# The tail of a small vision tower in two passes: all four MLPs, then four interleaved channel attentions

### What is the reference?

```python
h = tokens(x)                                   # sin/cos features times W, [4, 513, 192] with the class row
y = layernorm(h)
# attention block (8 heads), then its MLP, exact gelu:
x1 = attention(rmsnorm(y)) + y
h = h + x1 + gelu(rmsnorm(x1) @ w1 + b1) @ w2 + b2      # w1 192x384, w2 384x192
# channel attention: 12 heads of 16 channels, softmax over channels
z = layernorm(h)
Q, K, V = split(z @ W1_w + W1_b, 3)
w = softmax(q.T @ k / sqrt(513))                # 16 x 16 per head
out = (w @ v).reshape(B, N, 192) @ W2_w + W2_b  # [heads, channels, tokens] read as [tokens, features]
x = layernorm_global(out + z)                   # one mean and variance over all images
x = layernorm_global(moe_top2(x) + x)
return h + x
```

### What does the change do?

The tail's order is rewritten in two passes. In the first, TensorE runs the MLPs of all four images one after another; in the second, the four channel chains run interleaved. For that, z and its statistics exist per image, gram, keys, weights and mix twice, and each image's chain has a bank of its own (3, 2, 0, 1), the last three of which the MLP has used before. The square roots before z are taken for images 0 to 2 together and for image 3 apart. The mixed values of both halves now use one pair of banks (4, 5) and both halves of the last flip the other (6, 7), each half waiting for the copy out of the half before it. The squares of image 3 move from VectorE to ScalarE. VectorE's stream is put in the same order as the two others.

```diff
-        z_tok = sb("z_tok", [128, 2, 4, DA])
+        stats4, mv4 = sb("stats4", [128, B, 4, 6]), sb("mv4", [128, B, 4, 2])
+        root4, inv4 = sb("root4", [128, B, 4]), sb("inv4", [128, B, 4])
+        z_tok = sb("z_tok", [128, B, 4, DA])
...
-        gram, keys = sb("gram", [DC + 1, 2, DA]), sb("keys", [DC + 1, 2, D])
-        weights, least, total, inv_w = sb("weights", [DC, 2, DC]), sb("least", [DC, 2]), sb("total", [DC, 2]), sb("inv_w", [DC, 2])
-        weightsT, mix, mix_bias = sb("weightsT", [DC, 2, DC]), sb("mix", [128, 2, 2, DC]), sb("mix_bias", [DC, 2])
+        gram, keys = sb("gram", [DC + 1, 2, 2, DA]), sb("keys", [DC + 1, 2, 2, D])
+        weights, least, total, inv_w = sb("weights", [DC, 2, 2, DC]), sb("least", [DC, 2, 2]), sb("total", [DC, 2, 2]), sb("inv_w", [DC, 2, 2])
+        weightsT, mix, mix_bias = sb("weightsT", [DC, 2, 2, DC]), sb("mix", [128, 2, 2, 2, DC]), sb("mix_bias", [DC, 2, 2])
...
+        CHAINS = (3, 2, 0, 1)
...
             def gram_of(b):
                 pe.wait_ge(z_ready, b * 4 + 4)
                 for k in range(2):
-                    out = bank[CHAIN][0:DC + k, DA * k:DA * k + DA]
+                    out = bank[CHAINS[b]][0:DC + k, DA * k:DA * k + DA]
                     for m in range(4):
-                        pe.matmul(out, z_tok[:, b % 2, m, block_rows(k)], z_tok[:, b % 2, m, :], start=m == 0, stop=False)
+                        pe.matmul(out, z_tok[:, b, m, block_rows(k)], z_tok[:, b, m, :], start=m == 0, stop=False)
                     mm = pe.matmul(out, c_mask[:, b, block_rows(k)], c_z[:, :], start=False, stop=True)
                 mm.then_inc(gram_done, 1)
...
-            def mixed_values(b):
+            def mixed_values(b, c):
                 pe.wait_ge(mixed_out, b + 1)
                 pe.wait_ge(z_out_a, b + 1)
                 pe.wait_ge(z_out_d, b + 1)
-                for c, pair in enumerate((P0, P1)):
-                    for w in range(2):
-                        for k in range(2):
-                            mm = pe.matmul(bank[pair[w]][0:DC, 0:HALF], mix[:, k, c, :], zT[:, k, b, HALF * w:HALF * w + HALF],
-                                           start=k == 0, stop=k == 1)
-                    mm.then_inc(o_done, 1)
-
-            def flip3(b, pairs):
+                if b or c:
+                    pe.wait_ge(o_out, 2 * b + c)
+                for w in range(2):
+                    for k in range(2):
+                        mm = pe.matmul(bank[P0[w]][0:DC, 0:HALF], mix[:, b % 2, k, c, :], zT[:, k, b, HALF * w:HALF * w + HALF],
+                                       start=k == 0, stop=k == 1)
+                mm.then_inc(o_done, 1)
+
+            def flip3(b, c):
                 pe.wait_ge(loaded[b], 32)
-                for c, pair in enumerate(pairs):
-                    for m in range(4):
-                        pe.transpose(bank[pair[m // 2]][0:DC, 128 * (m % 2):128 * (m % 2) + 128], rows[:, b, m, DC * c:DC * c + DC], s.ident[:, :])
-                    pe.transpose(bank[pair[1]][0:DC, 256:257], last_row[:, b, DC * c:DC * c + DC], s.ident[0:1, 0:1]).then_inc(flipped3, 1)
+                if c:
+                    pe.wait_ge(flipped_out_a, b + 1)
+                elif b:
+                    pe.wait_ge(flipped_out_d, b)
+                for m in range(4):
+                    pe.transpose(bank[P1[m // 2]][0:DC, 128 * (m % 2):128 * (m % 2) + 128], rows[:, b, m, DC * c:DC * c + DC], s.ident[:, :])
+                pe.transpose(bank[P1[1]][0:DC, 256:257], last_row[:, b, DC * c:DC * c + DC], s.ident[0:1, 0:1]).then_inc(flipped3, 1)
...
             cls_down()
+            pe.wait_ge(x_lo, 4)
+            flip1(2)
             up(1, 1)
+            pe.wait_ge(added_h, 2)
+            down(1, 0)
+            up(2, 0)
+            pe.wait_ge(added_h, 3)
+            down(1, 1)
+            pe.wait_ge(x_lo, 6)
+            flip1(3)
+            up(2, 1)
+            pe.wait_ge(added_h, 4)
+            down(2, 0)
+            up(3, 0)
+            pe.wait_ge(added_h, 5)
+            down(2, 1)
+            up(3, 1)
+            pe.wait_ge(added_h, 6)
+            down(3, 0)
+            pe.wait_ge(added_h, 7)
+            down(3, 1)
+
             pe.wait_ge(c_added, 1)
             cls_flip2()
             flip2(0)
-            pe.wait_ge(added_h, 2)
-            down(1, 0)
             pe.wait_ge(chan_in, 16 * 5)
             pe.wait_ge(c_z_out, 2)
             gram_of(0)
-            pe.wait_ge(x_lo, 4)
-            flip1(2)
-            keys_of(0)
-            pe.wait_ge(added_h, 3)
-            down(1, 1)
-            gates_of(0)
-            up(2, 0)
-            up(2, 1)
-            turn(0)
             pe.wait_ge(z_out_a, 1)
             pe.wait_ge(z_out_d, 1)
             flip2(1)
-            mix_of(0)
-            pe.wait_ge(added_h, 4)
-            down(2, 0)
-            pe.wait_ge(mixed_out, 1)
+            keys_of(0)
+            pe.wait_ge(added_h, 2 * B)
             gram_of(1)
-            pe.wait_ge(x_lo, 6)
+            gates_of(0)
             pe.wait_ge(z_out_a, 2)
             pe.wait_ge(z_out_d, 2)
-            mixed_values(0)
-            pe.wait_ge(added_h, 5)
-            down(2, 1)
+            flip2(2)
             keys_of(1)
-            pe.wait_ge(o_out, 1)
-            flip1(3)
+            pe.wait_ge(gelu_done, 2 * B * MC)
+            gram_of(2)
+            turn(0)
             gates_of(1)
-            up(3, 0)
-            up(3, 1)
-            turn(1)
-            pe.wait_ge(o_out, 2)
-            flip2(2)
-            mix_of(1)
-            pe.wait_ge(added_h, 6)
-            down(3, 0)
-            pe.wait_ge(mixed_out, 2)
-            gram_of(2)
-            pe.wait_ge(x_lo, 8)
+            mix_of(0)
+            keys_of(2)
+            pe.wait_ge(x_lo, 2 * B)
+            mixed_values(0, 0)
             pe.wait_ge(z_out_a, 3)
             pe.wait_ge(z_out_d, 3)
-            mixed_values(1)
-            pe.wait_ge(added_h, 7)
-            down(3, 1)
-            keys_of(2)
-            pe.wait_ge(o_out, 4)
-            flip3(0, (P0, P1))
+            flip2(3)
+            turn(1)
+            mixed_values(0, 1)
+            mix_of(1)
+            gram_of(3)
+            mixed_values(1, 0)
             gates_of(2)
-            pe.wait_ge(gelu_done, 2 * B * MC)
-            result(0, 0, UP)
+            keys_of(3)
+            mixed_values(1, 1)
             turn(2)
-            flip2(3)
-            mix_of(2)
-            pe.wait_ge(mixed_out, 3)
-            gram_of(3)
-            pe.wait_ge(added, 1)
-            result(0, 1, UP)
             pe.wait_ge(z_out_a, 4)
             pe.wait_ge(z_out_d, 4)
-            mixed_values(2)
-            keys_of(3)
-            pe.wait_ge(o_out, 6)
-            flip3(1, (P0, P1))
+            flip3(0, 0)
+            mix_of(2)
+            flip3(0, 1)
+            mixed_values(2, 0)
             gates_of(3)
+            pe.wait_ge(consts_set, 11)
+            result(0, 0, (2, 3))
+            mixed_values(2, 1)
+            turn(3)
+            pe.wait_ge(added, 1)
+            result(0, 1, (2, 3))
+            mix_of(3)
+            flip3(1, 0)
+            mixed_values(3, 0)
+            flip3(1, 1)
+            mixed_values(3, 1)
             pe.wait_ge(added, 2)
-            result(1, 0, UP)
-            turn(3)
+            result(1, 0, (2, 3))
+            pe.wait_ge(mixed_out, 4)
+            result(1, 1, (0, 1))
+            flip3(2, 0)
+            flip3(2, 1)
             pe.wait_ge(added, 3)
-            result(1, 1, UP)
-            mix_of(3)
-            pe.wait_ge(mixed_out, 4)
-            mixed_values(3)
-            pe.wait_ge(added_h, 2 * B)
+            result(2, 0, (2, 3))
             pe.wait_ge(added, 4)
-            flip3(2, ((DOWN, CHAIN), UP))
-            pe.wait_ge(o_out, 8)
-            result(2, 0, P0)
-            result(2, 1, P1)
-            flip3(3, ((DOWN, CHAIN), UP))
+            result(2, 1, (0, 1))
+            flip3(3, 0)
+            flip3(3, 1)
             pe.wait_ge(added, 5)
-            result(3, 0, P0)
+            result(3, 0, (2, 3))
             pe.wait_ge(added, 6)
-            result(3, 1, P1)
+            result(3, 1, (0, 1))
...
-            def take_roots4(b):
-                act.wait_ge(aggregated4, b * 4 + 4)
-                act.activation(root4[:, :], mv4[:, :, 1], ACT.Sqrt, bias=eps[:, :]).then_inc(rooted4, 1)
+            def take_roots4(b0, b1):
+                act.wait_ge(aggregated4, 4 * b1)
+                act.activation(root4[:, b0:b1, :], mv4[:, b0:b1, :, 1], ACT.Sqrt, bias=eps[:, :]).then_inc(rooted4, 1)
...
             act.wait_ge(consts_set, 1)
-            square(0)
+            square(0, yn)
+            act.wait_ge(squared_a, 4)
+            take_roots(0, 1)
             act.wait_ge(c_out, 1)
             act.activation(c_junk[:, :], c_y[:, :], ACT.Square, accum_out=c_ssq[:, :]).then_inc(c_squared, 1)
-            act.wait_ge(squared_a, 4)
-            act.wait_ge(squared_d, 4)
```

(183 more changed lines are left out.)

74 lines of the change are left out of this document (14 added, 60 removed).

### What did one profiled run look like?

How to read it: one execution, slowest core, us unless ns; L and a number is a source line. 1 busy time by engine, 2 the same in 40 slices (tenths; PEclk the granted TensorE clock), 3 DMA queues, 4 the chain that set the end, 5 groups by cost and what they waited for, 6 DMA issues and landing times. The chain is left out here.

```text
span 1050.0 us, 20047 instructions
## 1 busy us (share of the span) xinstructions
PE 919.6 (88%) x6459; PEld 805.8 (77%) x6459; DVE 722.6 (69%) x1700; ACT 663.3 (63%) x1226; POOL 142.0 (14%) x204
## 2 busy tenths in 40 slices
PE   5999999999988897889788978897878996699996
PEld 5899999999976776667667766775767875699993
DVE  7899979989543875487548754875654324688764
ACT  5767757758525876698668866885544321776761
POOL 1000000000010333033403440343200000000000
PEclk9999999999978999999999999899788979799996
DMA  8002101099704783468346834682301111433101
GB/s 259 22 21 94 36 31 35 20 142 138 113 25 142 230 244 82 123 215 252 85 121 208 252 92 122 213 255 58 102 1 31 31 31 31 139 126 105 55 1 61
DMA packets 83798, 114.06 MB, mean 109 GB/s; under 512 B 12271, under 2 KB 44476, under 8 KB 83724
## 3 DMA queue, kind: packets, MB, share of 16 engines
q1 hardware_dynamic: 83724, 113.18, 39.9%
HBM read 62.31 MB, written 47.67 MB: 105 GB/s over the span
## 5 line engine op out<-in xcount | busy, mean ns | idle before, releaser
L400 PE MATMUL psum<-w,feat 128*128 128x192 f32 x960 | 168.6, 331 | 13.8 <-ACT feat L330 10.2
L400 PEld LDWEIGHTS psum<-w,feat 128*128 128x128 f32 x960 | 157.1, 192 | 14.6 <-issue 10.2
L615 POOL TENSOR_SCALAR a_scores<-a_scores,a_inv 112x514 f32<-112x514 f32 (+1 forms) x160 | 112.9, 707 | 290.1 <-DVE a_inv L964 289.7
L949 DVE CUSTOM_DVE_ANT_0 a_scores<-psum,a_bias 112x514 f32<-112x514 f32 (+1 forms) x160 | 109.7, 688 | 48.8 <-PE psum L688 42.2
L837 ACT ACTIVATE a_scores<-a_scores,a_least 112x514 f32<-112x514 f32 (+1 forms) x160 | 116.6, 729 | 13.8 <-DVE a_least L949 13.1
L418 PE MATMUL psum<-w_parts,parts 128*128 128x384 f32 x368 | 112.9, 371 | 3.3 <-DVE parts L232 2.8
L701 PE MATMUL psum<-ident,a_scores 112*112 112x112 f32 (+1 forms) x800 | 102.6, 260 | 13.8 <-DVE a_probsT L959 8.4
L330 ACT ACTIVATE feat<-turn 128x1024 f32<-128x1024 f32 (+1 forms) x60 | 58.4, 974 | 85.3 <-DVE turn L215 52.6
L688 PE MATMUL psum<-a_kh,a_q 128*112 128x258 f32 (+1 forms) x320 | 101.6, 338 | 7.1 <-DVE a_q L919 4.2
L701 PEld LDWEIGHTS psum<-ident,a_scores 112*112 112x112 f32 (+1 forms) x800 | 77.9, 137 | 35.2 <-POOL a_scores L615 17.9
L642 PE MATMUL psum<-h1T,place 96*128 (+3 forms) x320 | 86.2, 408 | 13.3 <-DVEq L912 6.9
(11 more groups left out here) (284 smaller groups left out, 1848.5 us busy)
## 6 DMA issues: line engine op xcount, KB each, us to landing
shear<-a_pos SPq DMA_DIRECT2D x128, 224.9 KB, 3.8
a_bias<-shear SPq DMA_DIRECT2D x128, 224.4 KB, 3.9
shear<-zero SPq DMA_DIRECT2D x20, 448.9 KB, 17.7
e_fc<-in_e_fc_dram SPq DMA_DIRECT2D x16, 384.0 KB, 4.2
x<-in_xT_dram SPq DMA_DIRECT2D x20, 256.0 KB, 3.1
e_proj<-in_e_proj_dram SPq DMA_DIRECT2D x8, 576.0 KB, 5.6
shear<-a_pos SPq DMA_DIRECT2D x32, 130.5 KB
a_bias<-shear SPq DMA_DIRECT2D x32, 130.3 KB
```

What stands on the lines that cost most here:

```text
L400: mm = pe.matmul(sums[m][:, 0:D], feat[:, r, j, 0, 128 * m:128 * m + 128], w[:, k, :], start=begins, stop=ends)
L615: pool.tensor_scalar(row, row, inv[0:TILES[g % NT][1], g % TT:g % TT + 1], 1.0, ALU.mult, ALU.mult).then_inc(weighed, 1)
L949: dve.tensor_tensor_reduce(halves(scores[0:r, g % TT, 0:PADL]), psum2(score_pair(g), r), halves(bias[0:r, g % MR, :]), -1.0 / 8, BIG, ALU. ...
```

### How long did it take before?

| | |
|---|---|
| median of three runs | 1064.32 us (1052.65 to 1065.53) |
| profiled execution | 1051.8 us, span 1050.0 us, mean granted clock 0.942 |
| busy in the span | TensorE 919.6 us (88%), VectorE 722.6 us (69%), ScalarE 663.3 us (63%) |
| tail phase | first matmul (L1166) at 734.14 us, next phase's first matmul (L1026) at 888.14 us |
| busy from 750 to 868 us | TensorE 102.1 us, VectorE 50.2 us, ScalarE 46.4 us of 118 us |

### What did the forecast say?

TensorE was taken to set the pace in the tail, busy 102.1 of 118 us. The sum 10 - 5 + 8 = 13 us led from 1064.3 to about 1051, likeliest 1050 us, between 1035 and 1063.

### Did it help?

New time over old: 0.9744, so faster.

The kernel after takes 1029.01 us (median of four runs, 1027.26 to 1031.92) against 1058.96 us of the kernel before (four runs, 1052.65 to 1065.53): a ratio of 0.9744, 95% interval 0.9694 to 0.9795. A later comparison gave 1036.53 against 1056.94 us, ratio 0.9790 (0.9719 to 0.9860).

A forecast was written before the change was run, and what follows sets the result against it.

The forecast's parts named there:

- The Gelu waits vanish: Tail, MLP up projection: 10 of TensorE's 11.0 us of waits for Gelu output go, as nine table loads leave ScalarE.
- New waits: Tail, seam between the passes and shared flip banks of the last two images: about 5 us of waits added.
- Other waits: Tail, channel chains: banks per image remove the order gram, keys, gates, mix across images; no size given.
- Eight us back from the clock: Tail, slow stretches about the idle ones: 8 of about 17 us of full speed not granted come back.
- The rival: Second pass: no MLP work fills chain waits, clock falls, waits grow by 12, ending at 1080 us; slower by over 2%: 0.06.
- The base: Whole kernel before: 1064.3 us as start of the sum, two of three measured times at the upper end of their spread.

### Why the direction was right and the size wrong

The forecast took 13 us off: 10 us of waits for a Gelu output that vanish, 5 us of new waits, and 8 us that the clock gives back, from 1064.3 to about 1050 us. The tail became 23.1 us shorter (154.0 to 130.9).

The main cause of the gain is ScalarE's table loads. In the old order each image went through Sqrt, Gelu and Exp, twelve loads of 1.28 us in the tail; the new order needs three. With the loads alone taken out of the old kernel (Identity in place of Exp and of the later roots, order and banks as before), the kernel took 1039.49 us instead of 1058.70, and its tail 133.3 us instead of 154.0, which is 20.7 us less. With eight loads put back into the new order, the tail took 143.3 us, which is 12.4 us more. So the loads are worth 12 to 21 us of the 23.1, by the order in which they stand; the order with its banks is worth about 2.4 us where the loads are gone already, and 10.7 us where eight have been put back, since it also takes away waits that the loads do not make.

Point by point:

- *The Gelu waits vanish, 10 of 11.0 us.* Right, and all of them did. The reason was right for about two thirds of them: with the loads taken out of the old kernel 3.8 of the 11.0 us stayed, and with eight loads put back into the new one 6.5 us came back. The loads fell just where TensorE had only the last third of an up projection left to issue and waited up to 4.67 us for the bank; two loads, 2.6 us, lie in that longest wait. The rest came from ScalarE's old order, in which a Gelu stood behind an Exp that waited for VectorE.
- *New waits of about 5 us at the seam and in the shared flip banks.* Right: 4.2 us.
- *Other waits.* This is the step that failed. The forecast told that per-image banks free the chains, but gave it no price. In the 118 us that it read, 15.9 us were idle, of which about 11 were waits for the Gelu; the other 5 us, and the rest of the tail, entered the sum as nothing. Old waits of 6.5 us went besides the Gelu ones: for z, for the mix matrix, for the added output, for a row back from DRAM and for a split x (1.3 us of the 2.1 for z went with the loads alone). TensorE's idle time in the tail fell by 12.7 us (26.5 to 13.7), not by the 5 of the sum.
- *Eight us back from the clock.* Right in kind and somewhat small for these two traces: the same 757 matmuls took 127.5 us at a granted clock of 0.86 and 117.2 us at 0.92, 10.4 us less; between the second traces of the two kernels it is 8.8 us (127.1 and 118.3). The low clock is in good part a consequence of the waits here. In the old kernel with 68 idle transposes put into three Gelu waits, the 24 matmuls behind the longest wait took 3.42 instead of 5.27 us, and the tail became 4.5 us shorter although 7.9 us of work were added to it. The Trainium skill says in "TensorE: Matmul & The Clock Gate", Part 1, that the gate has two levels and that activity releases it. The traces agree on the levels, with 1.47 and 2.89 us for the same eight matmuls, the levels of 2.4 and 1.2 GHz. On the release they agree only in part: in a second trace of the kernel after, TensorE was busy for 20.00 of 20 us and the granted clock was 0.61.
- *The rival, a second pass with nothing to fill the waits of its chains.* Not what happened, since the four interleaved chains, each with its own bank, fill each other's waits. The run that kept the first pass and put the chains one after another in one bank took 1067.49 us, more than the kernel before: its tail was 164.5 us instead of 130.9, with 29.9 us idle instead of 13.7 and 134.6 us busy instead of 117.2 for the same matmuls, at a clock of 0.84 instead of 0.92. So grouping by pass takes the MLP, the old filler, away, and the interleaving with its banks is what pays for that. The two changed together in that run, so which of them pays how much stays open, as does what own banks would do without the new order.
- *The base.* The forecast started at 1064.3 us, a median of three; with more runs the kernel before has medians from 1056.9 to 1059.0 us. The kernel after had medians of 1029.0 and 1036.5 us on two occasions, while its tail took 130.9 and 132.5 us. The rest is scatter of the attention phase ahead of the tail, which ended at 734 us in one trace of either kernel and at 741 and 742 us in the others. From tail to tail the change is worth 20 to 23 us; the 30 us between the first medians hold some 7 us that lie outside the tail, by subtraction: no trace shows them, and that they are this scatter is not shown. With 23.1 us in place of 13, the forecast would have been 1041 us. The 12 us from there to 1029.0 us are 5 us of the base and these 7.

So both halves of the sum were short in size, by 7.7 us of idle time and 2.4 of clock. The range, down to 1035 us, held the second median but not the first; that the second fell inside is luck of the scatter as much as of the sum.

The Trainium skill gives, in "ScalarE: Activation LUTs", under "What ACT_TABLE_LOAD costs", about 1283 ns for the load and about 1380 ns more for a drain. The load agrees to the nanosecond. The drain isn't seen in the trace of the kernel before: from the end of one instruction to the load, and from the load to the next activation, there are 0.02 us or less (782.57 us load, 783.87 root, 784.18 load, 785.48 Gelu). Counted with that page's drains, nine loads would be an estimated 24 us of ScalarE; by the loads in the trace they are 11.5.

### What carries over to other kernels?

Count the table loads in each stage and look at what they stand in front of: eleven loads of 1.28 us were 14 us of an engine that was busy 38% of the tail, and taking them out shortened the tail by 20.7 us, since the worst of them came between a matmul and the bank that it waited for. Add the slow matmuls behind a wait to its price: taking loads out saved 9.2 us of waits and 11.5 us of busy time, and putting eight back cost 6.1 and 6.4 us, so waits came to about twice their length there. Look at the order of the engine that is waited for as well, and not only at its loads: a third of the Gelu waits stayed when the loads were gone. Before work is regrouped by kind, ask what filled the waits of the part that is left alone; with the chains one after another in one bank this regrouping made the kernel 0.8% slower than before. And price every wait of the stage, not the largest alone: here the small ones held 6.5 us.

### What did the runs show of the hardware that was not expected?

Work without any use can make TensorE finish earlier. 7.9 us of transposes in waits shortened the tail by 4.5 us: the matmuls that count took 5.8 us less, and 6.6 us of idle time went.

The same program scatters by 14 us between executions (1052.5 to 1066.1 us in 17 runs). In the second trace of the kernel before, the granted clock in the attention phase was 0.93 where it was 0.96, and the phase ended 6.5 us later, with the instructions the same; the tail moved by only 1.6 us.

The granted clock was low in places without any wait. In a second trace of the kernel after, TensorE was busy for all of 20 us early in the tail and the clock was 0.61, where the first trace had 0.90 for the same work; 18 matmuls of a down projection, some 10 us behind the last wait, took 4.13 us there instead of 2.23. So the busy time of one trace can be off by several us in one stretch. Over the whole tail it evened out: the two traces of the kernel before differ by 0.5 us of busy time, and those of the kernel after by 1.1 us.
